# Node stage of a graph layer: heads summed by scaled adds of one block on VectorE, mean and norm applied on ScalarE

**Profiler page.** One profiled execution on the slowest core, in us unless ns is written; L12 is line 12 of the kernel. 1 busy time (PEld: TensorE's weight loads), 2 busy tenths in 40 slices (PEclk: granted clock), 3 DMA queues, 4 the chain that ended last, 5 costly groups with the idle time before them and its releaser, 6 DMA issues. The chain is left out here.

```text
span 6217.5 us, 161562 instructions
## 1 busy us (share of the span) xinstructions
PE 4736.7 (76%) x32911; PEld 3096.5 (50%) x32912; DVE 4845.5 (78%) x24173; ACT 3924.7 (63%) x10375; POOL 3974.4 (64%) x5737
## 2 busy tenths in 40 slices
PE   1357777777777775688888888888648888885799
PEld 0234444444444443355444444444335555554799
DVE  6568788788778774799999999999967777777233
ACT  3056666666666664688888888888766666665000
POOL 2257777777777777466666666666558888886000
PEclk8579899899999997899999999999879999997899
DMA  8956666666666665655555555555347777774798
GB/s 216 269 201 228 222 213 225 226 221 218 225 224 217 224 225 184 187 155 155 155 155 156 154 155 155 155 155 155 112 127 216 215 217 217 215 216 139 305 361 339
DMA packets 910050, 1259.92 MB, mean 203 GB/s; under 512 B 267924, under 2 KB 774787, under 8 KB 891092
## 3 DMA queue, kind: packets, MB, share of 16 engines
q1 hardware_dynamic: 777704, 841.96, 46.6%
q0 software_dynamic: 92624, 333.99, 14.2%
q10 hardware_dynamic: 39580, 82.35, 3.7%
HBM read 832.11 MB, written 425.87 MB: 202 GB/s over the span
## 5 line engine op out<-in xcount | busy, mean ns | idle before, releaser
L869 POOL DMA_INDIRECT rows<-rowS,idx x1616 | 1621.4, 1003 | 521.5 <-issue 505.1
L1540 DVE CUSTOM_DVE_ANT_1 junk<-bufh,attb 128x128 bf16<-128x128 f32 x7296 | 1723.3, 296 | 14.4 <-ACT bufh L1580 7.9
L1509 POOL TENSOR_SCALAR one<-io128b,bufh 128x128 bf16<-128x128 bf16 x912 | 805.8, 884 | 740.9 <-DMA bufh<-rows 740.8
L940 DVE TENSOR_SCALAR one_c<-ioc,codes,pairS 128x392 bf16<-128x392 f16 x2352 | 905.3, 385 | 296.3 <-DMA pairS<-pairs 193.4
L2275 PE MATMUL psm<-msg,onem 128*128 128x260 f32 x3648 | 919.1, 395 | 204.3 <-issue 183.5
L1108 PE MATMUL psa<-one_c,one_s 128*128 128x392 bf16 x2352 | 567.1, 353 | 475.5 <-ACT cnts L994 449.0
L2275 PEld LDWEIGHTS psm<-msg,onem 128*128 128x128 f32 x3648 | 644.5, 190 | 478.6 <-issue 406.8
L1620 PE MATMUL pre<-P3h,oneT 128*128 x5472 | 757.0, 275 | 0.0
L1576 ACT ACTIVATE lg<-pre 128x512 f32<-128x512 f32 x912 | 544.6, 597 | 311.9 <-PE pre L1620 307.0
L2241 DVE TENSOR_TENSOR msg<-oj,alpha 128x512 f32<-128x512 f32 x608 | 517.6, 851 | 218.0 <-issue 194.4
L2211 ACT ACTIVATE dist_m<-io,nloA 128x128 f32<-128x128 f32 x1216 | 455.0, 398 | 353.6 <-PE psm L2275 335.4
(11 more groups left out here) (300 smaller groups left out, 8394.6 us busy)
## 6 DMA issues: line engine op xcount, KB each, us to landing
bufh<-rows SPq DMA_DIRECT2D x912, 322.0 KB, 3.1
oj<-rows SPq DMA_DIRECT2D x912, 256.0 KB, 3.1
adj<-adj SPq DMA_DIRECT2D x70, 1568.0 KB, 9.8
adj<-cnts ACTq DMA_DIRECT2D x49, 1568.0 KB
eaS<-in_edge_attr_dram SPq DMA_DIRECT2D x201, 256.0 KB
low<-dlow SPq DMA_DIRECT2D x202, 252.0 KB
adj_early<-adj SPq DMA_DIRECT2D x28, 1568.0 KB, 8.5
rows<-blanktail POOLq DMA_DIRECT2D x20, 1610.0 KB, 42.6
```

Of the source, the lines that this page charges most:

```text
L869: eng.indirect_dma_start(out=m["rows"][h], out_offset=bass.IndirectOffsetOnAxis(ap=idx[s][:, k:k + 1], axis=0), in_=rows[s][:, k, :], in_o ...
L940: eng.tensor_scalar(one_c[r][:, k, :], m["ioc"][:, :], m["codes"][:, span(t * GQ + q, 1)], pair[q][:, k, 1:2], ALU.add, ALU.is_equal)
L1509: eng.tensor_scalar(one[j % PRE][:, 1, :], m["io128b"][:, :], buf[j][:, 1, 0, C + D:C + D + 1], 0.0, ALU.add, ALU.is_equal).then_inc(secon ...
L1540: ins = eng.tensor_tensor_reduce(junk[q][:, k * H + h, :, :], buf[j][:, k, :, h * D:(h + 1) * D], attb[:, :, h, :], 1.0, 0.0, ALU.mult, AL ...
```

**Old kernel.**

| | before |
|---|---|
| time, median of 3 runs | 6208.74 us (6204.22 to 6209.27) |
| the profiled execution: its own time, its span | 6219.19 us, 6217.5 us |
| busy: TensorE, VectorE, ScalarE, GpSimd | 76%, 78%, 63%, 64% of the span |
| first instruction of the node stage (w0d set to zero) | 5686.14 us from the start |
| first transfer of the stage behind it (w1d) issued | 5775.05 us |
| TensorE starts on the adjacency blocks | 5794.79 us |

**Reference program.**

```python
def _layernorm(x, axis=-1, eps=1e-05):
    m = jnp.mean(x, axis=axis, keepdims=True)
    v = jnp.var(x, axis=axis, keepdims=True)
    return (x - m) / jnp.sqrt(v + eps)
...
    # inside _L0_gnn_ref: attention over 206250 edges, 4 heads
    alpha = segment_softmax(alpha, i, N_NODES)
    msg = out_j * alpha[:, :, None]
    aggr = jax.ops.segment_sum(msg, i, num_segments=N_NODES)
    out = aggr.mean(1) + bias
...
    # inside _L1_gnn_ref: two graph convolutions, then relu
    h = x @ W
    msgs = h[src] * norm[:, None]
    out = jax.ops.segment_sum(msgs, dst, num_segments=n)
...
    x = _layernorm(x + _L0_gnn_ref(x, edge_attr_64, ...), axis=-1)
    x = _layernorm(x + _L1_gnn_ref(x, edge_index, ...), axis=-1)
    return x
```

**Patch.** The tiles `by0` to `by3` and the semaphores of the heads go. VectorE adds each head to the residual with one `scalar_tensor_tensor` for each block and head (x = head * weight + x on 128x64 elements), seven blocks and then one wait for completion for each of the four heads. The row sum times -1/64 is kept as `less`; x is not centred. ScalarE's squares take `less` as bias. VectorE forms `shift` = `less` * `rs`, and ScalarE writes the normed x as rs * x + shift, one activation for each block. ScalarE copies the transposed tile after the middle cast instead of ahead of it. GpSimd only sets `w0d` to zero.

```diff
@@ -2322,21 +2322,16 @@
     with ExitStack() as ctx:
         rec = sb(ctx, "rec", [P, NB, H], fp32)
         wd = sb(ctx, "w0d", [P, P], fp32)
-        by0 = sb(ctx, "by0", [P, BC, D], fp32)
-        by1 = [sb(ctx, f"by1{q}", [P, BC, D], fp32) for q in range(2)]
-        by2 = [sb(ctx, f"by2{q}", [P, BC, D], fp32) for q in range(2)]
-        by3 = sb(ctx, "by3", [P, BC, D], fp32)
         gs = [sb(ctx, f"gs0{q}", [P, BC, D], fp32) for q in range(2)]
         square = sb(ctx, "square0", [P, BC, D], fp32)
         xT = sb(ctx, "xT0", [P, PW + P], fp32)
-        mean, ssq, var, rs, tt = (sb(ctx, f"ln0_{s}", [P, NB], fp32) for s in ("mean", "ssq", "var", "rs", "tt"))
+        less, ssq, var, rs, tt, shift = (
+            sb(ctx, f"ln0_{s}", [P, NB], fp32) for s in ("less", "ssq", "var", "rs", "tt", "shift"))
         psT = ps(ctx, "psT0", [P, 512], fp32)
         psW = ps(ctx, "psW0", [P, 512], fp32)
         v = sem(ctx, "v_node")
-        rec_ready, head1, head23, taken1, taken23, added23 = (
-            sem(ctx, f"node_{s}") for s in ("rec", "head1", "head23", "taken1", "taken23", "added23"))
-        centred, squares, var_ready, root, normed = (
-            sem(ctx, f"node_{s}") for s in ("centred", "squares", "var", "root", "normed"))
+        averaged, squares, var_ready, root, scaled, normed = (
+            sem(ctx, f"node_{s}") for s in ("averaged", "squares", "var", "root", "scaled", "normed"))
         turned, xT_ready, times, gs_ready, hi, rest1, mid, rest2, lo = (
             sem(ctx, f"node_{s}") for s in ("turned", "xT", "times", "gs", "hi", "rest1", "mid", "rest2", "lo"))
         w_zero, w_in, adj_in = sem(ctx, "w0_zero"), sem(ctx, "w0_in"), sem(ctx, "adj_early")
@@ -2347,12 +2342,6 @@
 
         def bc(t, c):
             return t[:, own(c)][:, :, None].to_broadcast([P, BC, D])
-
-        def head(c, h):
-            return acc[:, own(c), h * D:(h + 1) * D]
-
-        def weight(c, h):
-            return rec[:, own(c), h, None].to_broadcast([P, BC, D])
 
         @block.sync
         def _(eng):
@@ -2366,33 +2355,25 @@
         @block.gpsimd
         def _(eng):
             eng.memset(wd[:, :], 0.0).then_inc(w_zero, 1)
-            eng.wait_ge(rec_ready, 1)
-            for c in range(n_it):
-                wait(eng, head23, c)
-                wait(eng, taken23, c - 1)
-                eng.tensor_tensor(by3[:, :, :], head(c, 3), weight(c, 3), ALU.mult).then_inc(added23, 1)
-                eng.tensor_tensor(by2[c % 2][:, :, :], head(c, 2), weight(c, 2), ALU.mult).then_inc(added23, 1)
-                eng.wait_ge(added23, 2 * c + 2)
-                eng.tensor_tensor(by2[c % 2][:, :, :], by2[c % 2][:, :, :], by3[:, :, :], ALU.add)\
-                   .then_inc(head23, 1)
 
         @block.scalar
         def _(eng):
-            def first_head(c):
-                eng.wait_ge(rec_ready, 1)
-                wait(eng, taken1, c - 1)
-                for b in range(BC):
-                    ins = eng.activation(by1[c % 2][:, b, :], acc[:, c * BC + b, D:2 * D], ACT.Copy,
-                                         scale=rec[:, c * BC + b, 1:2])
-                ins.then_inc(head1, 1)
-
             def sum_squares(c):
-                eng.wait_ge(centred, c + 1)
+                eng.wait_ge(averaged, c + 1)
                 wait(eng, squares, c)
                 for b in range(BC):
-                    ins = eng.activation(square[:, b, :], x[:, c * BC + b, :], ACT.Square,
-                                         accum_out=ssq[:, c * BC + b:c * BC + b + 1])
+                    n = c * BC + b
+                    ins = eng.activation(square[:, b, :], x[:, n, :], ACT.Square, bias=less[:, n:n + 1],
+                                         accum_out=ssq[:, n:n + 1])
                 ins.then_inc(squares, 1)
+
+            def normalise(c):
+                eng.wait_ge(scaled, c + 1)
+                for b in range(BC):
+                    n = c * BC + b
+                    ins = eng.activation(x[:, n, :], x[:, n, :], ACT.Identity, bias=shift[:, n:n + 1],
+                                         scale=rs[:, n:n + 1])
+                ins.then_inc(normed, 1)
 
             def take_root(c):
                 eng.wait_ge(var_ready, c + 1)
@@ -2408,12 +2389,9 @@
                 eng.wait_ge(ready, c + 1)
                 eng.activation(parts[:, own(c), n, :], gs[c % 2][:, :, :], ACT.Copy).then_inc(done, 1)
 
-            first_head(0)
             for s in range(n_it + 3):
                 if 0 <= s - 3:
                     cast(s - 3, 2, rest2, lo)
-                if s + 1 < n_it:
-                    first_head(s + 1)
                 if 0 <= s - 1 < n_it:
                     take_root(s - 1)
                 if 0 <= s - 2 < n_it:
@@ -2421,9 +2399,11 @@
                 if s < n_it:
                     sum_squares(s)
                 if 0 <= s - 1 < n_it:
-                    keep_turned(s - 1)
+                    normalise(s - 1)
                 if 0 <= s - 2 < n_it:
                     cast(s - 2, 1, rest1, mid)
+                if 0 <= s - 1 < n_it:
+                    keep_turned(s - 1)
 
         @block.tensor
         def _(eng):
@@ -2452,29 +2432,25 @@
                 eng.wait_ge(v, n.n)
 
             def heads(c):
-                xs = x[:, own(c), :]
-                done(eng.tensor_tensor(by0[:, :, :], head(c, 0), weight(c, 0), ALU.mult))
-                done(eng.tensor_tensor(xs, xs, by0[:, :, :], ALU.add))
-                eng.wait_ge(head1, c + 1)
-                eng.tensor_tensor(xs, xs, by1[c % 2][:, :, :], ALU.add).then_inc(taken1, 1)
-                eng.wait_ge(taken1, c + 1)
-                eng.wait_ge(head23, c + 1)
-                eng.tensor_tensor(xs, xs, by2[c % 2][:, :, :], ALU.add).then_inc(taken23, 1)
-                eng.wait_ge(taken23, c + 1)
-                done(eng.tensor_reduce(mean[:, own(c)], xs, AX.X, ALU.add))
-                done(eng.tensor_scalar(mean[:, own(c)], mean[:, own(c)], 1.0 / D, None, ALU.mult))
-                eng.tensor_tensor(xs, xs, bc(mean, c), ALU.subtract).then_inc(centred, 1)
+                for h in range(H):
+                    for b in range(c * BC, (c + 1) * BC):
+                        ins = eng.scalar_tensor_tensor(x[:, b, :], acc[:, b, h * D:(h + 1) * D], rec[:, b, h:h + 1],
+                                                       x[:, b, :], ALU.mult, ALU.add)
+                    done(ins)
+                done(eng.tensor_reduce(less[:, own(c)], x[:, own(c), :], AX.X, ALU.add))
+                eng.tensor_scalar(less[:, own(c)], less[:, own(c)], -1.0 / D, None, ALU.mult).then_inc(averaged, 1)
 
             def variance(c):
                 eng.wait_ge(squares, c + 1)
                 eng.tensor_scalar(var[:, own(c)], ssq[:, own(c)], 1.0 / D, LN_EPS, ALU.mult, ALU.add)\
                    .then_inc(var_ready, 1)
 
-            def scaled(c):
+            def scale(c):
                 eng.wait_ge(root, c + 1)
                 done(eng.reciprocal(rs[:, own(c)], rs[:, own(c)]))
                 newton_rsqrt(eng, v, n, var[:, own(c)], rs[:, own(c)], tt[:, own(c)])
-                eng.tensor_tensor(x[:, own(c), :], x[:, own(c), :], bc(rs, c), ALU.mult).then_inc(normed, 1)
+                eng.wait_ge(averaged, c + 1)
+                eng.tensor_tensor(shift[:, own(c)], less[:, own(c)], rs[:, own(c)], ALU.mult).then_inc(scaled, 1)
 
             def weighted(c):
                 eng.wait_ge(times, c + 1)
@@ -2488,8 +2464,7 @@
                                   ALU.subtract).then_inc(ready, 1)
 
             done(eng.tensor_scalar(rec[:, :, :], acc[:, 0:NB, C:C + H], float(H), 1e-37, ALU.mult, ALU.max))
-            eng.reciprocal(rec[:, :, :], rec[:, :, :]).then_inc(rec_ready, 1)
-            eng.wait_ge(rec_ready, 1)
+            done(eng.reciprocal(rec[:, :, :], rec[:, :, :]))
             for s in range(n_it + 3):
                 if 0 <= s - 3:
                     remainder(s - 3, 1, mid, rest2)
@@ -2500,7 +2475,7 @@
                 if 0 <= s - 2 < n_it:
                     weighted(s - 2)
                 if 0 <= s - 1 < n_it:
-                    scaled(s - 1)
+                    scale(s - 1)
                 if 0 <= s - 2 < n_it:
                     remainder(s - 2, 0, hi, rest1)
```

**Predicted.** The node stage's VectorE-ScalarE loop was taken as the bound: full rounds lose about 5 us, the drain 1.3 us, the fill gains about 4.5 us, so about 2 us slower. Predicted 6210 us, range 6201 to 6219.

**Effect.** The kernel needs nearly the same time, 0.34% more.

The changed kernel took 6231.77 us (median of 9 runs, 6225.44 to 6239.29) beside 6210.69 us for the kernel before (9 runs, 6204.22 to 6217.66): 1.0034 times the time, 95% interval 1.0024 to 1.0044, so about 21 us slower (15 to 27 us). 6210 us was forecast, in a range of 6201 to 6219.

What follows compares the result with a forecast made beforehand.

Steps and rivals of the forecast that it cites:

- the ring: Node stage, seven chunks: one loop ties VectorE and ScalarE together; a round of 11.08 or 9.18 us becomes about 11.4.
- ScalarE's stretch: Node stage, root to next remainder: normalising activations, 1.76 us, replace copies and a wait, 1.0 us; 4.41 becomes about 5.15.
- Where the change acts, and that it reaches the end: Node stage, seven chunks: the next stage begins only when this ends, so a round's gain or loss reaches the end.
- GpSimd's cost: Node stage: GpSimd's presence costs a round about 1.9 us, which goes; the fill gains about 4.5 us without waits for it.
- The heads: VectorE, remainder to root: 28 instructions of 64 elements at 0.15 to 0.17 us, near 4.9 us, replace about 2.6 us.
- The sum: Node stage: four full rounds lose about 5 us, drain 1.3 us, fill gains about 4.5 us; about 2 us slower.
- The drain: End of the node stage: another 1.3 us lost, the last chunk being normalised in 1.8 us instead of 0.6.
- The strongest way to the other side: VectorE's 196 small instructions at 0.10 us each save about 11 us against the estimate: 6200 us; chance of faster 0.04.

**Why the prediction was wrong.**

The main cause of the 21 us: in the node stage VectorE and ScalarE wait for each other once per chunk, so what either adds to this ring comes on top. The change made both halves dearer. Ahead of the root of the norm VectorE now sums a chunk's heads in 28 instructions of 64 elements, 5.97 us, where four of 448 elements took 2.63 us (ScalarE and GpSimd formed three of the products). Behind the root ScalarE runs seven normalising activations and reads a bias in those and in the squares, 6.24 us to VectorE's next subtraction (the second remainder) instead of 4.41 us. The stage grew from 80.78 to 99.17 us, and nothing behind it changed. The runs take the 18.4 us apart, each against the line above it. The stage runs from first head to last cast; the fill ends, and the drain begins, at a second remainder:

| kernel | stage | step | fill | four full rounds | drain |
|---|---|---|---|---|---|
| before | 80.78 us | | 28.78 | 40.54 | 11.46 |
| GpSimd's heads left out of it | 68.42 us | -12.4 us | 20.20 | 36.76 | 11.46 |
| heads summed by 28 small adds on VectorE, norm as before | 90.39 us | +22.0 us | 28.77 | 50.15 | 11.47 |
| the change: mean and norm on ScalarE too | 99.17 us | +8.8 us | 29.11 | 54.74 | 15.32 |

The prediction had the ring right and its terms too small. Of the 16.6 us that it missed (18.4 less the forecast 1.8), the price of the small adds is about 7.5 us (1.07 us in each of seven chunks) and ScalarE's stretch about 5.5 us (1.09 us, five times), both worked out from the rows; most of the rest is the drain and a wait for TensorE in the fill. Point by point:

- **Where the change acts, and that it reaches the end: right.** The next stage's matrix load was issued 17.2 us later (18.4 us of stage less 0.8 us of earlier start and 0.4 us at the stages' border), and from there to the end both profiles take 442.4 to 442.5 us.
- **GpSimd's cost: right for a round, wrong in its reason for the fill.** The prediction gave 1.9 us a round for GpSimd's presence, and had the fill come out 4.5 us shorter because VectorE would no longer wait for GpSimd. With GpSimd's part left out of the kernel before, the rounds fell from 11.08 to 9.2 us and the fill by 8.6 us, 12.4 us of stage in all. But VectorE waited for GpSimd only once, 1.09 us; the rest was stretched instructions: its centring took 1.33 us with GpSimd at work and 0.62 us without, its 7-element variance 1.09 against 0.17 us. The gain was real, and the small adds took all of it back in the fill (20.20 to 28.77 us) and nearly twice as much over the stage.
- **The heads: the mechanism right, the term too small.** It took 0.15 to 0.17 us for one small add and 4.9 us for a chunk's 28, by the spacing of a 128-element bf16 compare elsewhere in the kernel. They took 5.97 us, 0.213 us each. With a constant in place of the weight read from memory the same 28 took 4.27 us, 0.152 us each: 0.061 us of each is that read. Even the forecast's low end for a chunk, 4.2 us and 0.4 us for completions, is 1.4 us under that; it is nearer to the instruction without its memory operand. The Trainium skill (Vector Engine (DVE) Microarchitecture Reference, section on measured stream behaviour on trn2) gives 1.0417 ns a column and about 75 ns an instruction, from 1024 columns and more, which makes about 142 ns for 64 elements, an estimate. The run with the constant is near it, with 152 ns, waits for completion included; the adds with the weight from memory show 213 ns, which that figure does not give.
- **ScalarE's stretch: wrong.** Root to next remainder was forecast as 5.15 us and took 6.24 us. The prediction took the squares as unchanged and priced the normalising activations like those of head 1, which read a scale but no bias. Both now read a bias too: the squares went from 240 to 332 ns and the normalising ones took 425 ns against head 1's 334 ns. Without the biases they fell back to 240 and 333 ns, root to remainder to 4.94 us, and the stage to 91.04 us. So 8.1 us of the stage's growth is the price of 98 biases. The Trainium skill (ScalarE: Activation LUTs, what ACT_TABLE_LOAD costs) says that each operand of one value per partition adds about 93 ns to an activation; these rows agree, with 92 ns for the bias and 94 ns for the scale (334 against 240 ns).
- **The sum: fill, rounds and drain all missed the same way.** The full round came to 13.68 us where 11.4 was forecast, which makes 9 us over four rounds. The fill was forecast 4.5 us shorter and came out 0.3 us longer: three chunks of heads at 1.1 us above the forecast, ScalarE's longer stretch once, and a new wait of 0.88 us for TensorE's product.
- **The drain: only the last chunk's normalising was counted.** It was forecast 1.3 us longer and was 3.9 us longer. The last chunk cost 2.0 us more: from VectorE's first instruction on TensorE's product to the normed x it is 4.20 us instead of 2.20, the seven activations alone 2.42 us where 1.8 was forecast. The other 1.9 us is work that moved behind the round's end. TensorE's product comes 3.0 us after ScalarE starts to copy the turned tile in both kernels, but that copy started 1.15 us ahead of the last full round's remainder before (5756.16 against 5757.31) and starts 0.71 us behind it now (5771.78 against 5771.07). With the heads alone changed the drain stayed 11.5 us and with norm and order alone it was 15.3 us, so it belongs to these.
- **The two halves do not simply add.** With the heads alone changed the stage took 90.39 us; with the norm alone, heads on three engines, 85.76 us, so 9.6 and 5.0 us, not 18.4 together. The norm adds 1.15 us to a round wherever GpSimd is idle (12.53 to 13.68 us beside the small adds, 9.19 to 10.34 us beside three-engine heads). Where GpSimd works it shortens the round instead, from 11.08 to 10.60 us, because only a 7-element scaling is stretched ahead of the root (0.43 us instead of 0.17) and the rest falls into VectorE's wait for ScalarE.
- **The strongest way to the other side: false.** It supposed 0.10 us for a small add; even without the memory operand it is 0.152 us.

Left open: the order of ScalarE's copy of the turned tile was not changed by itself, so every number above for the norm includes it. Where the copy now stands it waits for TensorE (0.74 us) and no remainder waits for it. In its old place it would hold back the middle cast, by the rows about 1.8 us a round (5743.10 to 5744.95, an estimate); no run shows it.

**What to carry to other kernels.**

Before an instruction over a whole tile is split into one per block, so that a per-partition scalar can be fused, count instructions, not operations: here seven instructions of 64 elements took 1.49 us (a quarter of 5.97) where a product and an add over 448 elements took 1.3 us, and a lone add 0.66 us, each with its wait for completion. Price an activation or a fused add by a row with the same operands from memory, bias and scale each. Where two engines hand work back and forth, follow the ring from wait to wait: work moved from one to the other leaves its length unless it gets cheaper on the way, and an engine off the ring can still lengthen it by slowing one on it. When an instruction is moved past the end of a round, look for it again in the drain.

**What the runs showed of the hardware that was not expected.**

- An activation of 128x64 fp32 took 240 ns with neither bias nor scale from memory, 332 to 334 ns with either, and 425 ns with both; back to back, seven with a scale took 1.76 us and seven with both 2.41 us.
- A `scalar_tensor_tensor` of 128x64 fp32 started every 0.213 us on average with its scalar in memory and every 0.152 us with a constant, one wait for completion in seven included.
- GpSimd's three 448-element instructions beside VectorE cost 12.4 us of an 80.8 us stage in which VectorE waited for them once, for 1.09 us; beside the changed norm the same instructions cost 0.26 us in each round in which they ran (10.60 against 10.34 us).
